# An RWKV attention and mixture-of-experts layer: squares on ScalarE, 16 router matmuls, single PSUM banks, another order, a subtraction on GpSimd

### What is the reference?

```python
x = L0_attn_x                                   # (8, 2048, 256) float32
x = x + _layernorm(attn(_layernorm(x)))         # attn: k, v, r from time-mixed rows, wkv scan over time
x = x + _layernorm(ffn(_layernorm(x)))          # ffn: 8 experts, top 2, and a shared expert

# attn
k = einsum('btd,ed->bte', xk, Wk); v = ... Wv; r = ... Wr
rwkv = wkv_log_space(w, time_first, k, v) * sigmoid(r)     # recurrence over t
return einsum('btd,ed->bte', rwkv, Wo)
# ffn
logits = xf @ router_w; probs = softmax(logits); topw, topi = top_k(probs, 2)
routed = sum over the two experts of topw * (silu(xf @ w1[e]) @ w2[e])
gate, up = split(xf @ shared_gate_up)
shared = sigmoid(xf @ shared_gate_w) * ((silu(gate) * up) @ shared_down)
return routed + shared
```

### What was edited?

- The sums for the variance of the attention output and of the residual row come from ScalarE (`Square` with an accumulated sum) in place of `bn_stats` and `bn_aggr` on VectorE. The mean of the attention output is taken out of `Wo` once, ahead of the chunks, so that its rows have mean zero, and the mean of the residual row is that of the input row. The constants that were kept for the last stage fall away.
- The router's product takes 16 matmuls per chunk, not 24: the high and the low part of its weights lie beside each other (20 columns), and VectorE adds the two parts.
- Eight PSUM banks are assigned one by one in place of four pairs, and products are issued and waited for by halves.
- The low part of the shared expert's inner rows is made by GpSimd in one instruction of 128x1024, not by VectorE in two.
- The gate's sigmoid is made by `Exp` and a reciprocal, not by `Tanh`.
- All five engines go through the work of the chunks in another order. A chunk now passes through up to five iterations of the loop.

```diff
...
+        pK = [PS[1], PS[4]]
+        pV = [PS[0], PS[1]]
+        pR = [PS[5], PS[4]]
+        pO = [PS[4], PS[7]]
+        pG = [PS[6], PS[3]]
+        pU = [PS[7], PS[3]]
+        pN = [PS[2], PS[6]]
+        pT1 = [PS[1], PS[0]]
+        pT2 = [PS[6], PS[5]]
+        pRT, pRK = PS[0], PS[0]
...
+            def scale_o(m):
+                pool.wait_ge(s_sqo, n(m, NT, NT))
+                if m:
+                    pool.wait_ge(s_x1, n(m - 1, NT, NT))
+                g.tensor_scalar(var[:, 1, :], sq[:, 0, :], 1.0 / D, EPS, ALU.mult, ALU.add).then_inc(s_va[1], 1)
+                pool.wait_ge(s_va[1], m + 1)
+                g.tensor_tensor(rstd[:, 1, :], var[:, 1, :], mhalf[:, :], ALU.pow).then_inc(s_rs[1], 1)
+
+            def scale_h2(m):
+                pool.wait_ge(s_sqh, n(m, NT, NT))
+                if m:
+                    pool.wait_ge(s_h2, n(m - 1, NT, NT))
+                g.tensor_scalar(var[:, 2, :], sq[:, 1, :], 1.0 / D, EPS, ALU.mult, ALU.add).then_inc(s_va[2], 1)
+                pool.wait_ge(s_va[2], m + 1)
+                g.tensor_tensor(rstd[:, 2, :], var[:, 2, :], mhalf[:, :], ALU.pow).then_inc(s_rs[2], 1)
+                pool.wait_ge(s_rs[2], m + 1)
+                g.tensor_tensor(nb[:, 2, :], nmx[:, m % 4, :], rstd[:, 2, :], ALU.mult).then_inc(s_nb[2], 1)
+
+            def shared_low(m):
+                pool.wait_ge(s_shh, m + 1)
+                if m:
+                    pool.wait_ge(s_dn, n(m - 1, 2, 2))
+                g.tensor_tensor(shl[:, :, :], hf[:, :, :], shh[:, :, :].bitcast(F32), ALU.subtract).then_inc(s_shl, 2)
...
-            for i in range(-2, NCH + 2):
-                if i == NCH:
+            for i in range(NCH + 3):
+                if i == NCH + 1:
 
                     pool.wait_ge(s_ev, NCH)
                     pool.wait_ge(s_bv, NCH)
                     g.memset(zt[:, :, 0:D + E], 0.0).then_inc(s_zt, 1)
                     g.tensor_copy(zt[:, :, D + E:XW], sinki[:, :, :]).then_inc(s_zt, 1)
                 if on(i - 2):
-                    scatter(i - 2, 1)
-                if on(i - 1):
-                    if i - 1:
-                        pool.wait_ge(s_x1, n(i - 2, NT, NT))
-                    norm_scale(1, i - 1)
-                    if i - 1:
-                        pool.wait_ge(s_h2, n(i - 2, NT, NT))
-                    norm_scale(2, i - 1)
-                if on(i + 2):
-                    if i + 2:
-                        pool.wait_ge(s_nx, n(i + 1, NT, NT))
-                    norm_scale(0, i + 2)
-                if on(i - 1):
-                    scatter(i - 1, 0)
+                    scale_o(i - 2)
+                if on(i):
+                    scale_in(i)
+                if on(i - 3):
+                    scatter(i - 3, 0)
+                    scatter(i - 3, 1)
+                if on(i - 2):
+                    scale_h2(i - 2)
+                if on(i - 3):
+                    shared_low(i - 3)
...
-                norm_scale(w, c // 2)
-                pool.wait_ge(s_nb[w], c // 2 + 1)
-                g.tensor_tensor(csum[:, c % 2, :], nb[:, w, :], cst[:, c, :], ALU.add).then_inc(s_cc, 1)
+                norm_scale(w, c // 2, mv[:, w - 2, :, :], nmn[:, w - 3, :])
...
+            def squares_o(m):
+
+
+                if m:
+                    act.wait_ge(s_va[1], m)
+                for j in range(NT):
+                    act.wait_ge(s_O, n(m, 2, j // 2 + 1))
+                    if n(m, NT, j) >= 2:
+                        act.wait_ge(s_sqo, n(m, NT, j) - 1)
+                    A.activation(sqo[:, 0, j % 2, :], o_tile(j), ACT.Square, accum_out=sq[:, 0, j:j + 1]).then_inc(s_sqo, 1)
+
+            def squares_h2(m):
+
+                act.wait_ge(s_x1, n(m, NT, NT))
+                act.wait_ge(s_nb[0], m + 1)
+                if m:
+                    act.wait_ge(s_va[2], m)
+                for j in range(NT):
+                    if n(m, NT, j) >= 2:
+                        act.wait_ge(s_sqh, n(m, NT, j) - 1)
+                    A.activation(sqo[:, 1, j % 2, :], x1[:, j, :], ACT.Square, bias=nmx[:, m % 4, j:j + 1],
+                                 accum_out=sq[:, 1, j:j + 1]).then_inc(s_sqh, 1)
...
-            for i in range(-2, NCH + 1):
+            for i in range(NCH + 4):
+                if on(i - 3):
+                    h2_high(i - 3)
+                if on(i - 1):
+                    own_exp(i - 1)
+                if on(i - 2):
+                    squares_o(i - 2)
+                if i == NCH + 1:
+                    experts_high(EORDER[4:7])
+                if on(i - 1):
+                    beta(i - 1)
+                    alpha(i - 1)
+                if on(i - 3):
+                    routed_exps(i - 3)
+                    gate_weight(i - 3)
+                if on(i):
+                    x_normed(i)
+                A.preload_act_table(ACT.Silu)
+                if on(i - 3):
+                    gate(i - 3)
+                if on(i):
+                    turned_high(i)
+                if on(i - 2):
+                    squares_h2(i - 2)
+                if i == NCH + 1:
+                    experts_high(EORDER[7:E])
+                if on(i - 1):
+                    r_tanh(i - 1)
                 A.preload_act_table_set("natural_log_exp_and_others")
                 if on(i - 1):
-                    routed_exps(i - 1)
+                    reciprocal(i - 1)
+                if on(i - 4):
+                    shared_out(i - 4)
                 if on(i):
-                    reciprocal(i)
-                    rw_high(i)
-                if on(i + 1):
-                    k_out(i + 1)
-                if on(i + 2):
-                    x_normed(i + 2)
+                    k_out(i)
                 if on(i - 1):
-                    shared_high(i - 1)
-                if i == NCH - 1:
-                    experts_high()
-                if on(i + 1):
-                    beta(i + 1)
-                    v_out(i + 1)
-                    alpha(i + 1)
-                if on(i - 1):
-                    shared_out(i - 1)
+                    rw_high(i - 1)
+                if i == NCH + 0:
+                    experts_high(EORDER[0:4])
+                if on(i - 2):
+                    h2_normed(i - 2)
+                if on(i - 3):
+                    shared_high(i - 3)
                 if on(i):
-                    h2_normed(i)
-                if on(i + 1):
-                    own_exp(i + 1)
-                if on(i):
-                    h2_high(i)
-                if on(i + 2):
-                    turned_high(i + 2)
-                A.preload_act_table(ACT.Silu)
-                if on(i + 1):
-                    r_tanh(i + 1)
-                if on(i):
-                    gate_weight(i)
-                    gate(i)
-
-            act.wait_ge(s_csp, 1)
-            copy(csT, pD[1][:, 0:P]).then_inc(s_csT, 1)
+                    v_out(i)
...
-            V.tensor_scalar(x1[:, 0:2, :].rearrange("p j d -> p (j d)"), flat(vv)[:, H * D:2 * H * D], 0.5, None,
-                            ALU.mult).then_inc(s_tmp, 1)
-            dve.wait_ge(s_tmp, 13)
+
+            wo_in = flat(vv)[:, H * D:2 * H * D].rearrange("p (a n) -> p a n", a=H)
+            V.tensor_reduce(wom[:, :], wo_in, AX_X, ALU.add).then_inc(s_prep, 1)
+            dve.wait_ge(s_prep, 6)
+            V.tensor_scalar(wom[:, :], wom[:, :], 1.0 / D, None, ALU.mult).then_inc(s_prep, 1)
+            dve.wait_ge(s_prep, 7)
+            for a in range(H):
+                V.tensor_scalar(x1[:, a, :], wo_in[:, a, :], wom[:, a:a + 1], 0.5, ALU.subtract, ALU.mult
+                                ).then_inc(s_tmp, 1)
+            dve.wait_ge(s_tmp, 14)
...
-            def stats_o(m):
-                dve.wait_ge(s_O, m + 1)
-                stats(1, m, o_tile)
-
             def residual(m):
+                dve.wait_ge(s_O, n(m, 2, 2))
...
-            def stats_h2(m):
-                dve.wait_ge(s_x1, n(m, NT, NT))
-                stats(2, m, lambda j: x1[:, j, :])
...
-            def shared_low(m):
-                dve.wait_ge(s_shh, m + 1)
-                if m:
-                    dve.wait_ge(s_dn, m)
-                for f in range(H):
-                    V.tensor_tensor(shl[:, f, :], hf[:, f, :], shh[:, f, :].bitcast(F32), ALU.subtract
-                                    ).then_inc(s_shl, 1)
-
-            for i in range(-2, NCH + 2):
+                    V.tensor_tensor(hf[:, f, :], hf[:, f, :], pU[f][:, :], ALU.mult).then_inc(s_mul, 1)
+
+            for i in range(NCH + 4):
+                if on(i - 3):
+                    residual(i - 3)
+                if i == NCH + 2:
+                    experts_low(EORDER[3:E])
+                if on(i - 4):
+                    place(i - 4)
+                    weights(i - 4)
+                if on(i - 2):
+                    sums(i - 2)
+                    weighed(i - 2)
                 if on(i - 1):
-                    weighed_sums(i - 1)
+                    turned_low(i - 1)
```

(203 more changed lines are left out.)

251 lines of the change are left out of this document (109 added, 142 removed).

### What did one profiled run look like?

One profiled execution on the slowest core, in us unless ns is written; L12 is line 12 of the kernel. 1 busy time (PEld: TensorE's weight loads), 2 busy tenths in 40 slices (PEclk: granted clock), 3 DMA queues, 4 the chain that ended last, 5 costly groups with the idle time before them and its releaser, 6 DMA issues.

```text
span 2022.2 us, 35048 instructions
## 1 busy us (share of the span) xinstructions
PE 1637.3 (81%) x10021; PEld 1445.5 (71%) x10021; DVE 1620.1 (80%) x4073; ACT 1214.5 (60%) x2006; POOL 1027.5 (51%) x1112
## 2 busy tenths in 40 slices
PE   4899999999998999999999987589999999930000
PEld 3787887887887787887887776479999999930000
DVE  4889889888888888889888877568877878858877
ACT  4666666666666566667666655357777777723332
POOL 1354454454444354355355334236666676646665
PEclk9899999899998898899899888689999999975555
DMA  3133232222222122122122212355555555559996
GB/s 89 51 109 106 87 112 89 76 96 85 78 97 82 65 97 95 65 97 95 65 97 90 70 59 71 121 197 157 162 162 162 160 161 157 162 195 378 406 388 260
DMA packets 148940, 270.62 MB, mean 134 GB/s; under 512 B 21712, under 2 KB 92752, under 8 KB 148752
## 3 DMA queue, kind: packets, MB, share of 16 engines
q1 hardware_dynamic: 123504, 197.31, 30.1%
q0 software_dynamic: 25248, 71.07, 9.4%
HBM read 144.37 MB, written 123.94 MB: 133 GB/s over the span
## 4 chain that ended last, share of the span: by engine, by line
PE 37%; DVE 22%; POOL 17%; issue 11%; DMA 7%; ACT 3%; SPq 2%; DVEq 0%; ACTq 0%; POOLq 0%
PE PS L1198 15%; POOL d_xd L486 12%; PE PS L1391 9%; PE PS L1371 9%; DVE bst L821 5%; PE PS L1349 3%; DVE st L891 3%; POOL rstd L475 2%; DVE x L868 2%; DMA al<-d_y 2%; ACT L697 2%; DVE h2l L934 2%; DVE st L879 2%; POOL var L472 2%; DMA be<-d_y 2%
## 5 line engine op out<-in xcount | busy, mean ns | idle before, releaser
L486 POOL DMA_INDIRECT d_xd<-h2n,ixs x256 | 272.3, 1064 | 519.7 <-DVE sgw L1004 429.6
L1198 PE MATMUL PS<-hTh,wqh 128*128 128x512 f32 x768 | 306.4, 399 | 9.2 <-DVE hTl L928 9.2
L1198 PE MATMUL PS<-hTl,wqh 128*128 128x512 f32 x768 | 306.1, 399 | 0.0
L1198 PE MATMUL PS<-hTh,wql 128*128 128x512 f32 x768 | 305.9, 398 | 0.0
L472 POOL TENSOR_SCALAR var<-mv 128x4 f32<-128x4 f32 x128 | 107.7, 842 | 256.9 <-DVE mv L826 250.9
L1198 PEld LDWEIGHTS PS<-hTh,wqh 128*128 128x128 f32 x768 | 146.2, 190 | 42.0 <-issue 5.8
L475 POOL TENSOR_TENSOR rstd<-var,mhalf 128x4 f32<-128x4 f32 x128 | 168.5, 1317 | 10.7
L1198 PEld LDWEIGHTS PS<-hTh,wql 128*128 128x128 f32 x768 | 145.7, 190 | 35.5
L1198 PEld LDWEIGHTS PS<-hTl,wqh 128*128 128x128 f32 x768 | 145.8, 190 | 31.8
L516 POOL DMA_INDIRECT d_y<-xin,ixb x90 | 104.6, 1162 | 81.7 <-DVE xin L1138 65.1
L1198 PE MATMUL PS<-h2h,wgh 128*128 128x512 f32 x256 | 132.2, 516 | 0.0
(11 more groups left out here) (297 smaller groups left out, 5810.0 us busy)
## 6 DMA issues: line engine op xcount, KB each, us to landing
xin<-in_L_attn_x SPq DMA_DIRECT2D x32, 512.0 KB, 4.0
x<-in_L_attn_x SPq DMA_DIRECT2D x32, 512.0 KB, 3.9
d_x<-x SPq DMA_DIRECT2D x32, 512.0 KB, 2.9
d_ys<-ysh SPq DMA_DIRECT2D x32, 512.0 KB, 2.9
kk<-d_xd SPq DMA_DIRECT2D x34, 272.0 KB
vv<-d_xd SPq DMA_DIRECT2D x34, 272.0 KB
tr<-d_xd SPq DMA_DIRECT2D x34, 272.0 KB
dl<-d_xd SPq DMA_DIRECT2D x33, 272.0 KB
```

The source lines that it names most:

```text
L486: g.indirect_dma_start(d_xd, bass.IndirectOffsetOnAxis(ap=ixs[:, k:k + 1], axis=0), h2n[:, j, :], None).then_inc(s_sct, 16)
L1198: ins = mm_(out_ap, l, r, start=(k == 0), stop=(k == len(todo) - 1))
```

### How fast was the old version?

| | us |
|---|---|
| median of 3 runs | 2029.61 (2022.97 to 2030.56) |
| profiled execution, its own time | 2023.92 |
| its span | 2022.2 |
| TensorE busy | 1637.3 (81%) |
| VectorE busy | 1620.1 (80%) |
| ScalarE busy | 1214.5 (60%) |
| GpSimd busy | 1027.5 (51%) |

### What did the forecast say?

The prediction took TensorE to bound the chunks, at less than full clock. From 2030 us it took 102 us saved in 32 chunks and added 15 us for draining the deeper pipeline, giving 1943 us, range 1885 to 2005.

### What happened to the run time?

The edit saved 1.9% of the run time.

The changed kernel takes 1983.75 us (median of 10 runs, 1982.01 to 1990.06); the kernel before takes 2022.39 us beside it (median of 10, 2013.01 to 2030.56). The ratio is 0.981, with a 95% interval of 0.9788 to 0.9833: 39 us less, of the 87 that were forecast. The profiled execution took 1979.32 us, with a span of 1977.3 and a mean granted clock of 0.891.

A forecast was written before the change was run, and what follows sets the result against it.

The forecast's parts named there:

- TensorE sets the pace, with a floor of 31.4 us: In the 32 chunks: TensorE, busy 35.4 us of a 37.2 us period, bounds it; at best 31.4 us after the change.
- Eight router matmuls give 0.8 us a period: TensorE in each chunk: the eight router matmuls that go, starting 0.10 us apart, save 0.8 us.
- VectorE gives up 6 us and comes to 26: VectorE in each chunk: loses eight bn_stats, two subtractions and small aggregates, some 6 us, from 31.7 to about 26.
- Eight squares cost ScalarE 4 us and leave it at 29: ScalarE in each chunk: gets eight squares at 0.47 us, 4 us in all, and goes from 24.6 to 29.
- Nothing but TensorE is then near the pace: In each chunk: other engines are well below TensorE, most waiting and half-clock time goes, and a period takes 34 us.
- A saving of 3.2 us in 32 periods, 102 us: The 32 chunks: each period falls from 37.2 to 34 us, saving 3.2 us, 102 us in all.
- 15 us for the deeper pipeline: Draining of the chunk pipeline: about one iteration deeper, engines wait for one another, some 15 us lost.
- Nothing in the last stages: After the chunks: expert blocks stay the same, and the last stage, limited by DMA, gains nothing to speak of.
- The feared case: In each norm's chain: squares and GpSimd make a 38 us period, clock still falls, 2071 us; chance of slower 0.08.

### Why the time fell, and why by less than half of what was forecast

**The main cause.** The change takes 2.13 us off a chunk's period (38.52 to 36.39, 66 us over the 31 periods). 0.88 us of that are the eight router matmuls that went: put alone into the kernel before they gave 30 us (1990.68 beside 2020.78, with an interval of 21 to 44). The remaining 1.25 us are what is left of the new order and the lighter VectorE, which were not taken apart. It is so little because the change put a wait in the place of the one that it removed. Before, TensorE waited 1.7 us in each period for the low part of h2; now its rank product, which numbers the rows of each expert, waits 2.0 to 3.7 us, 3.0 in the mean, for the mask from VectorE's `route`. `route` stands behind `own_value`, and that waits for alpha, which ScalarE makes from dl, a subtraction of VectorE. `own_value` stood ahead of `route` before, too, but it waited for nothing, and TensorE came to the rank product 8.5 us behind its first router matmul, not 6.1. With `route` put ahead of `own_value` and nothing else changed, the kernel took 1864.5 us: the period came to 32.3 us, of which TensorE was busy 32.2, and the granted clock to 0.99.

**What makes that wait long** is two parts of the change on the same chain. One is the subtraction given to GpSimd. It runs for some 3 us, and in 18 of 32 chunks it holds VectorE's copy of 128x2 elements, just ahead of dl, for 2.0 us. dl is late by that, and the rank wait, else mostly 2.0 to 2.2 us, is then 3.5 to 3.7. With the subtraction back on VectorE at its old place the kernel took 1931.2 us, 53 us less than the changed kernel, though VectorE had more to do. The other is the four squares that ScalarE does ahead of alpha: put behind alpha, and nothing else changed, they gave 1889.9 us, 94 us less. The two gains and that of the swap, 119 us, cannot be added, since each shortens the same wait.

**The clock doubles the price.** In 18 of the 19 periods with a rank wait of 3.5 to 3.7 us TensorE then worked for 3 to 6 us at a granted clock of 0.50 (512-column matmuls 0.43 us apart, not 0.23). In the other one the wait was 3.49 us, the clock stayed at 1.00, and the period took 35.7 us. So of the 3.4 us between a period of 34.3 and one of 37.7 the longer wait is 1.4 and the clock 2.0; in the long periods of 36.8 to 37.0 us the clock's part is 1.2. What decides whether the clock falls is not shown: the length of the wait alone does not, since it also fell in two of the ten periods with a wait of 2.0 to 2.2 us.

Point by point:

- *TensorE sets the pace, with a floor of 31.4 us.* Right, and slightly low: 32.2 us of busy time in a period of 32.3 where nothing was waited for.
- *Eight router matmuls give 0.8 us a period.* Right: 0.88.
- *VectorE gives up 6 us and comes to 26.* It comes to 28.0 us in a short period and 29.9 in a long one; the 2.0 between them are the hold, which the sum did not have.
- *Eight squares cost ScalarE 4 us and leave it at 29.* Right as a load: 28 us, with 3.4 for the squares. Wrong in that only the load was asked for.
- *"Nothing but TensorE is then near the pace", so most of the wait and of the half clock go, and a period is 34 us.* This is the step that failed. The wait for the low part of h2 did go, but the busy time of each engine says nothing of a chain through several of them: VectorE's dl, ScalarE's squares and alpha, VectorE's `own_value` and `route`, TensorE's rank product. Its wait of 3.0 us a period was not in the sum, and with `route` ahead of `own_value` it went and the period was 32.3 us. Some 34 us was reached in 9 of the 31 periods; 19 took 36.8 us or more. GpSimd's subtraction was taken for free and cost 53 us; the squares' place ahead of alpha cost 94.
- *A saving of 3.2 us in 32 periods, 102 us.* It was 66 us. Two errors met here. The mean period after is 2.4 us longer than the 34 of the forecast, 74 us in all; and the period before was read from a single one of 37.2 us, where the mean of all is 38.52, which gives back 41 us.
- *15 us for the deeper pipeline.* Too small, by 13: 19.5 us ahead of the first router product and 8.7 us behind the last, 28 us.
- *Nothing in the last stages.* Nearly: 7 us less in the expert blocks and the final sums together.

In sum 102 - 15 = 87 us were forecast; the spans show 66 - 28 + 7 = 45, the medians 39. The range of 1885 to 2005 us holds the time, but only by luck in part: without the period that was read too short the same sum would have given some 41 us less, 1902, and missed by 82. The feared case, that the squares and GpSimd get into the chain of the norms, named two of the right engines but the wrong chain: between 200 and 1150 us TensorE does not wait for a norm, and it waits 77.7 us for the mask of the rank product.

### What carries over to other kernels?

When work is moved off a busy engine, follow the chain on which it lands, and not the loads: find the one wait of the bounding engine, and look at what its producer has ahead of it in program order. An instruction placed just ahead of the awaited one, and itself waiting for something else (`own_value` ahead of `route`), costs the whole of that wait; swapping two neighbours gave 119 us here, three times what the change gave. Work given to GpSimd is priced with the instruction of VectorE that will start inside it: here 1.4 us were taken off VectorE in each chunk and 2.0 us of holding put on it in 18 of 32.

### What did the runs show of the hardware?

- A 128x1024 subtraction of GpSimd on SBUF can hold an instruction of VectorE that starts inside it until it ends: a copy of 128x2 elements took 2.17 us, not 0.17, and a 128x1024 subtraction with both inputs in SBUF 3.23 us, not 1.22. That is the Trainium skill's rule too: by SBUF — State Buffer, section Who interferes with whom, an instruction of VectorE that copies in a two-port mode, or one with two SBUF inputs against a GpSimd instruction that reads SBUF, waits for the whole of the other. The trace agrees, with the 2.0 us above.
- Not every instruction is held. In a short period GpSimd's subtraction ran from 797.09 to 800.14 us, and two subtractions that read PSUM and SBUF (h2l, 1.29 us for both, from 798.44) took what they took where it was not running (1.27 us from 587.35). So did the `bn_stats` of the input, 0.41 us each, 20 of which started inside it.
- The hold works the other way round as well. Where no instruction of VectorE was running when it began, as in the line below, GpSimd's subtraction took 2.35 to 2.42 us. Where it began inside VectorE's subtraction into dl, with 0.78 us of that left, it took 3.05, and inside a scan of 128x512 with 0.98 us left 3.17, that is 0.7 and 0.8 us longer.

```profile
1156.26 2.42 POOL L510 TENSOR_TENSOR shl<-hf,shh 128x1024 fp32r<-128x1024 f32 x1 [3.26 <-issue]
```

- GpSimd alone needed some 2.38 us for a 128x1024 subtraction, VectorE 1.22 us for the one into dl, a ratio of 1.95. The Trainium skill (GPSIMD Engine Reference, section Elementwise — side-by-side cycle accounting, on `tensor_tensor` of 2048 elements) has 1.96; the trace agrees.
- The same loop ran in two ways: the first 15 periods took 36.8 to 38.0 us (14 of them behind a held copy), the next 8 took 34.1 to 34.4. What brought it over was not found.
- In the changed kernel 18 of 19 waits of TensorE of 3.48 to 3.69 us came with a stretch at 1.2 GHz behind them, and two of ten of 2.0 to 2.2 us; with dl ahead of the copy it was 19 of 24 of 3.4 to 3.6 us. The length of the wait does not decide it alone.
